# Attention block, one core: outputs turned by plain transposes, halves added by VectorE

## The diff under test

The fold by a matrix of two stacked identities (64 columns, in full float32) becomes a plain transpose into 128 columns. The two halves then stand side by side in all 512 columns of the bank, and VectorE adds them with a reduction over pairs into a tile in SBUF, which it then divides. The denominators, which had stood beside the outputs, go to the first four columns of the other bank of the maxima, so the fold now waits for both banks. The last fold of a batch uses banks 7 and 6 in the same way.

```diff
-BANK_FOLD = BANK_MX[0]
+BANK_FOLD, BANK_DEN = BANK_MX
...
+        o_sum = sb("o_sum", [P, 4, DH])
...
-            def take_fold(h, q, stores, direct=False, bank=BANK_FOLD):
+            def take_fold(h, q, stores, direct=False, bank=BANK_FOLD, den=BANK_DEN):
                 dve.wait_ge(fold_full, h * NT + (q + 1))
-                src = ps[:, bank, 0:4 * (DH + 1)].rearrange("p (t c) -> p t c", c=DH + 1)
-                nc.vector.reciprocal(rden[:, :], src[:, :, DH]).then_inc(rden_ready, 1)
+                halves = ps[:, bank, :].rearrange("p (t a c) -> p t c a", a=2, c=DH)
+                nc.vector.tensor_reduce(o_sum[:, :, :], halves, op=ALU.add, axis=AX.X).then_inc(sum_ready, 1)
+                nc.vector.reciprocal(rden[:, :], ps[:, den, 0:4]).then_inc(rden_ready, 1)
+                dve.wait_ge(sum_ready, h * NT + (q + 1))
                 dve.wait_ge(rden_ready, h * NT + (q + 1))
                 if not direct:
                     dve.wait_ge(o_out[q % 2], stores + 16 * (q // 2))
                 dest = ob[:, q * 4:(q + 1) * 4, C - DH:C] if direct else o_st[:, q % 2, :, :]
-                nc.vector.tensor_tensor(dest, src[:, :, 0:DH],
+                nc.vector.tensor_tensor(dest, o_sum[:, :, :],
                                         rden[:, :].rearrange("p (t o) -> p t o", o=1).to_broadcast([P, 4, DH]),
                                         ALU.mult).then_inc(o_ready, 1)
...
-            def fold_output(slot, q, bank=BANK_FOLD):
+            def fold_output(slot, q, bank=BANK_FOLD, den=BANK_DEN):
                 pe.wait_ge(ot_ready, slot.h * NT + (q + 1))
                 pe.wait_ge(acc_ready, slot.units + (q + 1) * UPB)
                 for i in range(4):
-                    o, w = i * (DH + 1), slice(i * P, (i + 1) * P)
-                    nc.tensor.matmul(ps[:, bank, o:o + DH], ot[:, w], fold[:, :], start=True, stop=True)
-                    last = nc.tensor.matmul(ps[:, bank, o + DH:o + DH + 1], acc[:, q % 2, w], ones[:, :],
-                                            start=True, stop=True)
+                    w = slice(i * P, (i + 1) * P)
+                    nc.tensor.transpose(ps[:, bank, w], ot[:, w], ident[:, :])
+                    last = nc.tensor.matmul(ps[:, den, i:i + 1], acc[:, q % 2, w], ones[:, :], start=True, stop=True)
                 last.then_inc(fold_full, 1)
...
                 if folds(slot, u):
-                    pe.wait_ge(mx_free[0], slot.mx_half + steps_before(slot, u))
+                    for i in range(2):
+                        pe.wait_ge(mx_free[i], slot.mx_half + steps_before(slot, u))
                     fold_output(slot, FOLD[u])
```

More of the change, by code:

```diff
@@ L183, in program @@
         rden = sb("rden", [P, 4])
+        o_sum = sb("o_sum", [P, 4, DH])
         carrier = sb("carrier", [P, 1])
         ident = sb("ident", [P, P])
-        fold = sb("fold", [P, DH])
         ones = sb("ones", [P, 1])
@@ L213, in program @@
         ps = ctx.enter_context(nc.psum_tensor("ps", [P, 8, W], F32))
-        const_set, const_ready, fold_ready, par_in = sem("const_set"), sem("const_ready"), sem("fold_ready"), sem("par_in")
+        const_set, const_ready, par_in = sem("const_set"), sem("const_ready"), sem("par_in")
         bias_ready = sem("bias_ready")
@@ L240, in program @@
         acc_step, acc_ready, pv_done = sem("acc_step"), sem("acc_ready"), sem("pv_done")
-        fold_full = sem("fold_full")
+        fold_full, sum_ready = sem("fold_full"), sem("sum_ready")
         ot_ready, rden_ready, o_ready, o_out = sem("ot_ready"), sem("rden_ready"), sem("o_ready"), [sem("o_out0"), sem("o_out1")]
@@ L858, in _ @@
             dve.wait_ge(const_ready, 1)
-            nc.vector.tensor_tensor(fold[:, :], ident[:, 0:DH], ident[:, DH:P], ALU.add).then_inc(fold_ready, 1)
             nc.vector.tensor_tensor(bias_y[:, :], par[:, 1, :], par[:, 4, :], ALU.add).then_inc(bias_ready, 1)
@@ L943, in batch @@
                 output_norm(b, 2)
-                take_fold(b * HEADS + (HEADS - 1), NT - 1, 0, direct=True, bank=BANK_ACC)
+                take_fold(b * HEADS + (HEADS - 1), NT - 1, 0, direct=True, bank=BANK_ACC, den=BANK_PV)
                 for half in range(2):
@@ L1190, in _ @@
             pe.wait_ge(const_ready, 2)
-            pe.wait_ge(fold_ready, 1)
             for i in range(2):
@@ L1251, in batch @@
                         if (t, c) == (0, 0):
-                            fold_output(after, -1, bank=BANK_ACC)
+                            fold_output(after, -1, bank=BANK_ACC, den=BANK_PV)
                 if final:
```

## The program it belongs to

```python
x_out = x + _L0_conv_ref(_gn(x), ...)
# inside _L0_conv_ref
qkv = xn @ w_qkv + b_qkv
q, k, v = jnp.split(qkv, 3, axis=-1)
scores = jnp.einsum('bhqd,bhkd->bhqk', q, k) * scale
attn = jax.nn.softmax(scores, axis=-1)
o = jnp.einsum('bhqk,bhkd->bhqd', attn, v)
o = _layernorm(transpose(o), gamma2, beta2) @ w_out + b_out + xn
```

## The kernel as it stood

| what | value |
|---|---|
| time, median of 3 (lowest to highest) | 3950.65 us (3946.09 to 3952.14) |
| the profiled execution's own time, and its span | 3947.13 us, 3945.4 us |
| TensorE matmul busy | 3655.5 us (93%) |
| TensorE weight load busy | 2880.2 us (73%) |
| VectorE busy | 3249.6 us (82%) |
| ScalarE busy | 2618.0 us (66%) |
| GpSimd busy | 2705.9 us (69%) |
| mean granted TensorE clock | 0.964 |

### Its profile

How to read it: one execution, slowest core, us unless ns; L and a number is a source line. 1 busy time by engine, 2 the same in 40 slices (tenths; PEclk the granted TensorE clock), 3 DMA queues, 4 the chain that set the end, 5 groups by cost and what they waited for, 6 DMA issues and landing times. The chain is left out here.

```text
span 3945.4 us, 65569 instructions
## 1 busy us (share of the span) xinstructions
PE 3655.5 (93%) x16432; PEld 2880.2 (73%) x16432; DVE 3249.6 (82%) x5454; ACT 2618.0 (66%) x3861; POOL 2705.9 (69%) x1148
## 2 busy tenths in 40 slices
PE   4999999998899999999879999999887999999988
PEld 2787877876578787876657878787665787778866
DVE  6888878897788888889778888888978887888885
ACT  2677767776367777777537777777753776777774
POOL 4677777774467777777357777777735777777772
PEclk8999999998899999999889999999988999999999
DMA  2212112121322212112232122211222222122122
GB/s 96 49 41 44 40 31 44 41 64 69 118 43 41 44 41 43 41 38 64 78 103 43 41 43 41 44 41 38 62 94 86 42 41 44 41 43 41 38 62 75
DMA packets 281638, 210.58 MB, mean 53 GB/s; under 512 B 191120, under 2 KB 207504, under 8 KB 279184
## 3 DMA queue, kind: packets, MB, share of 16 engines
q1 hardware_dynamic: 281232, 205.92, 21.1%
HBM read 65.05 MB, written 48.23 MB: 29 GB/s over the span
## 5 line engine op out<-in xcount | busy, mean ns | idle before, releaser
L438 POOL TENSOR_TENSOR pl<-probs,ph 128x1024 fp32r<-128x1024 f32 x1024 | 2449.8, 2403 | 869.6 <-ACT ph L564 864.0
L705 DVE TENSOR_REDUCE nm<-ps 128x1 f32<-128x512 f32 x2048 | 1389.8, 685 | 347.6 <-PE ps L1020 340.6
L560 ACT ACTIVATE probs<-ps 128x512 f32<-128x512 f32 x2048 | 1109.4, 593 | 464.6 <-PE ps L1069 425.0
L564 ACT ACTIVATE ph<-probs 128x1024 fp32r<-128x1024 f32 x1024 | 1085.9, 1060 | 302.6 <-PE ps L1050 289.1
L1049 PE MATMUL ps<-ph,v_hl 128*128 128x512 f32 x2048 | 828.3, 404 | 58.4 <-POOL pl L438 31.7
L1068 PE MATMUL ps<-q_hh,k_hl 128*128 128x512 f32 x2048 | 819.0, 400 | 31.3 <-issue 26.7
L1069 PE MATMUL ps<-q_lm,k_h 128*128 128x512 f32 x2048 | 811.8, 396 | 0.0
L1050 PE MATMUL ps<-pl,v_hl 128*128 128x512 f32 x2048 | 811.4, 396 | 0.0
L1020 PE MATMUL ps<-k_hl,q_hh 128*128 128x512 f32 x2048 | 702.6, 416 | 60.8 <-DVE nm L705 34.0
L723 DVE TENSOR_TENSOR ps<-ps,probs 128x512 f32<-128x512 f32 x896 | 620.6, 693 | 70.3 <-ACT probs L560 65.4
L727 DVE TENSOR_TENSOR ps<-ps,probs 128x512 f32<-128x512 f32 x896 | 620.0, 692 | 6.6
(11 more groups left out here) (105 smaller groups left out, 2832.6 us busy)
## 6 DMA issues: line engine op xcount, KB each, us to landing
q_hh<-rs SPq DMA_DIRECT2D x224, 128.0 KB, 2.3
k_hl<-rs SPq DMA_DIRECT2D x224, 128.0 KB, 2.4
xb<-in_x_dram SPq DMA_DIRECT2D x16, 1024.0 KB, 8.2
z_scratch<-xb SPq DMA_DIRECT2D x16, 1024.0 KB, 4.6
vt<-z_scratch SPq DMA_DIRECT2D x64, 256.0 KB, 3.0
out_dram<-vt SPq DMA_DIRECT2D x64, 256.0 KB, 3.1
k_h<-rs SPq DMA_DIRECT2D x112, 128.0 KB, 2.4
q_lm<-rs SPq DMA_DIRECT2D x112, 128.0 KB, 2.4
```

The source lines that it names most:

```text
L438: nc.gpsimd.tensor_tensor(pl[:, u % 2, :], probs[:, u % 2, :], ph[:, u % 2, :], ALU.subtract).then_inc(pl_ready, 1)
L560: e = nc.scalar.activation(probs[:, u % 2, i * W:(i + 1) * W], ps[:, BANK_S[(2 * u + i + 64 * s) % 3], :], ACT.Exp, scale=SCALE).then_inc( ...
L564: nc.scalar.activation(ph[:, u % 2, :], probs[:, u % 2, :], ACT.Copy).then_inc(ph_ready, 1)
L705: nc.vector.tensor_reduce(nm4[:, q % 2, i, kc:kc + 1], ps[:, BANK_MX[n % 2], :], op=ALU.max, axis=AX.X, negate=True).then_inc(mx_free[n % ...
```

## Forecast, written ahead of the run

A TensorE-VectorE round trip was taken to bound each fold: 0.5 + 0.3 - 0.35, near 0.45 us, or 58 us over 128 folds, two thirds counted (38 us), giving 3990 us, range 3948 to 4030.

## Timing with the edit

Run time went up by 5.9%.

The changed kernel took 4182.25 us in the median (4177.44 to 4188.75), against 3951.03 us for the kernel before. The ratio is 1.0589, with a 95% interval of 1.0571 to 1.0607. So it is 231 us, or 5.9%, slower.

What follows compares the result with a forecast made beforehand.

Steps and rivals of the forecast that it cites:

- the division stays near 0.4 us: VectorE's division at a fold, after the added sum: claimed to keep its time, near 0.4 us.
- The sum of the halves: VectorE's added sum over all 512 columns at a fold: claimed to cost what the maximum over 512 does, 0.68 us.
- VectorE's part of the trip: VectorE's share of the TensorE-VectorE round trip at a fold, 0.73 us from reciprocal to division's end: 0.6 to 0.7 us longer.
- TensorE's wait for the division: TensorE's wait at a fold before writing the next scores for the maxima: 0.5 us more per fold.
- The wait for the second bank: TensorE's fold must wait for the second maximum bank's reduction: another 0.3 us per fold.
- The shorter fold: TensorE's weight loads at a fold, 1.90 us before: transposes replace two loads of each block by one, saving some 0.35 us.
- Two thirds let through: Of 58 us added over 128 folds, two thirds counted, 38 us, because GpSimd and ScalarE catch up in a longer gap.

## Looking back

### Why the prediction was wrong

The direction was right, and without the division's wait it would still have been: 16 us were lost then. But 231 us were lost where 38 had been forecast, and the time lies far above the range.

- **The main cause.** The division took 1.70 us in the median where it had taken 0.42, because the summed tile had been put into SBUF. With both inputs in SBUF, VectorE's division waits for the GpSimd subtraction that is under way, which runs 2.4 us and also reads SBUF: 124 of 128 divisions ended 0.28 to 0.38 us after a subtraction's end, and the four with GpSimd idle took 0.43. With the sum written to PSUM and nothing else changed, the kernel took 3964.22 us instead of 4182.25, so 218 of the 231 us are this tile's place.
- **The step that failed** was "the division stays near 0.4 us". It looked at the size of the operands and not at where they lie. By that step TensorE should have waited 0.5 us more per fold; its wait for the division grew by 1.63 (31.5 to 240.0 us over 128 folds). The kernel before held the warning: its split of the output weights (512 elements, both inputs in SBUF) took from 0.68 to 2.06 us for one shape.

```profile
L789 DVE TENSOR_TENSOR w_halves<-vt,v_hl x16: 678/1180/2064, 869.3 to 3807.3; 128x512 fp32r<-128x512 f32 x16
```

  Eight of the 16 started under a GpSimd subtraction, took 1.68 to 2.06 us and ended 0.55 us after it; the eight with GpSimd idle took 0.68. A wide spread in one shape on VectorE, beside a busy GpSimd, is what this looks like in a profile. The Trainium skill, page "SBUF — State Buffer", section "Who interferes with whom", names `tensor_tensor` with both inputs in SBUF as one that contends with GpSimd's reads. The measured ends agree, 0.28 us after GpSimd's in the changed kernel.
- **The clock was not in the sum.** TensorE's waits for the division became 2.1 us each on average (2.9 at most), and behind 57 of 120 such places its matmuls ran at the lower clock, 0.43 us apart instead of 0.23. The time at 1.2 GHz went from 284 to 519 us. Of the 231 us, 163 are the longer trips themselves (from TensorE's last weight load ahead of the fold to its first for the maxima), and 68 are left over. In the profiled executions the rest is 82 us behind those 57 trips, and nothing behind the other 63. A kernel with the old fold but three more reductions in the trip, whose results nothing used, had the same pattern (456 us at the lower clock, 270 us slower), so long waits bring it and not the transposes. No run held the clock up under the same waits, so how much of the rest is the clock's own is read from the trace and not isolated.
- **The sum of the halves** was forecast at 0.68 us and took 0.69. VectorE's part of the trip, forecast to grow by 0.6 to 0.7 us, grew by 0.65 (0.71 to 1.36) once the division read PSUM again, and TensorE's wait for the division, forecast to grow by 0.5 us per fold, then grew by 0.54:

```profile
PEld ps L1022 <- DVE o_st L744: 100.5, 112, 1.6
```

- **The wait for the second bank** was forecast at 0.3 us per fold, and the idle time ahead of the fold grew by 0.30. Alone, with the old fold, it made the kernel 23 us slower.
- **The shorter fold** was undersized: 0.35 us forecast, 1.90 to 1.14 us in a typical fold, so 0.76 us (0.66 in the mean of the folds that maxima follow). A block needs three loads instead of four, as foreseen, but the denominator loads between them went faster too. This is the main reason why the kernel with the sum in PSUM was only 16 us slower and not the forecast 38.
- **Two thirds let through** was a guess without support. With the clock hardly changed, the longer trips appeared in full in the time: 18 us of trips against 16 us of time with the sum in PSUM, 22 against 23 with the old fold and its denominators in the second bank. This guess made the forecast smaller and the undersized fold made it larger, so the two misses partly cancelled.

### What to carry to other kernels

When a VectorE operand moves from PSUM to SBUF, ask whether the instruction now has two SBUF inputs and what GpSimd is doing then: here a 0.42 us instruction became one that waits out a 2.4 us neighbour, in the chain that set the pace. Leaving the intermediate value in PSUM took the wait away, though the kernel was still 16 us slower than before the change. And a wait put on TensorE can cost more than its length, because matmuls behind it may run at the lower clock: count the slow ones before calling the sum complete.

### What the runs showed of the hardware that was not expected

- Twelve weight loads of a fold took 1.14 us when a transpose alternated with the two passes of a denominator (start to start of a block 0.28 us), and 1.44 us when the four transposes came first and the eight denominator passes behind them. The reason was not looked for.
- With denominators written to another bank than the outputs, the old fold took 1.78 us instead of 1.90 in the median, all else in it the same.
- A division that waits for GpSimd ends 0.28 us after it, less than the 0.42 us that it takes undisturbed. In the kernel before, the 512-element subtractions of the output weights ended 0.55 us after GpSimd's, with 0.68 undisturbed. So 0.13 to 0.14 us is missing at either size: some fixed part of the work seems to be done before the wait, or GpSimd lets go shortly before its shown end. No run looked into that.
- Waits of TensorE of 2.1 us on average were followed by the lower clock in 57 of 120 places in one execution and not in the others. What decides it at a single place was not found.
